# One 128-row offset product per pair, late weight integers on ScalarE, and softmax row sums in PSUM

**Profiler page.** The page is one execution under the profiler, slowest core; times in us unless marked ns, Lnnn a source line. Parts: engine busy times, 40 slices in busy tenths (PEclk is TensorE's granted clock), DMA queues, the critical chain, the costliest instruction groups (busy, mean ns, idle before and its releaser), DMA issues.

```text
span 447.8 us, 7542 instructions
## 1 busy us (share of the span) xinstructions
PE 273.3 (61%) x1924; PEld 136.7 (31%) x1924; DVE 400.0 (89%) x1294; ACT 343.5 (77%) x797; POOL 146.1 (33%) x322
## 2 busy tenths in 40 slices
PE   6778988987777733233323323189997787266461
PEld 4544434443222210000000000053343675142361
DVE  5878998878799999999999999949986988988987
ACT  2699976888999937999999999946766846548233
POOL 2400000001000003999999999980000005530020
PEclk9999999999555555555555555579999999588687
DMA  7700000000454431899899989693001300000002
GB/s 266 176 0 1 1 0 1 25 23 26 187 187 183 169 127 38 187 189 212 199 201 210 202 193 201 129 207 57 1 1 40 122 0 2 1 0 0 1 0 96
DMA packets 84250, 43.26 MB, mean 97 GB/s; under 512 B 69095, under 2 KB 74487, under 8 KB 84090
## 3 DMA queue, kind: packets, MB, share of 16 engines
q1 hardware_dynamic: 82650, 42.69, 37.5%
q10 hardware_dynamic: 1568, 0.21, 0.3%
HBM read 7.75 MB, written 1.58 MB: 21 GB/s over the span
## 4 chain that ended last, share of the span: by engine, by line
DVE 33%; ACT 30%; PE 20%; issue 14%; ACTq 2%; DMA 1%; DVEq 0%; SPq 0%
ACT mem L980 21%; PE ps L476 19%; DVE d_max L1110 5%; DVE mem L1107 4%; DVE mem L1277 3%; DVE mem L1528 3%; ACT mem L910 2%; ACT mem L946 2%; DVE m L1671 2%; DVE m L1672 2%; ACTq L980 1%; DMA mem<-in_x 1%; DVE mem L1535 1%; ACT mem L926 1%; DVE m L1110 1%
## 5 line engine op out<-in xcount | busy, mean ns | idle before, releaser
L476 PE MATMUL ps<-mem 64*128 64x256 bf16 (+5 forms) x1188 | 174.3, 346 | 104.0 <-DVE row_max L1362 80.0
L980 ACT ACTIVATE mem<-mem,neg_max 128x256 f32<-128x256 int16 x256 | 125.8, 493 | 8.1 <-DVE neg_max L1106 8.1
L476 PEld LDWEIGHTS ps<-mem 64*128 64x128 bf16 (+3 forms) x1188 | 67.0, 116 | 191.1 <-DVE row_max L1362 108.6
L1362 DVE CUSTOM_DVE_ANT_0 mem<-ps,fold,c 128x256 int16<-128x256 f32 x256 | 110.8, 470 | 0.3 <-DVE fold L1107 0.2
L432 POOL TENSOR_SCALAR mem<-mem,r_now 128x256 int16<-128x256 f32 x176 | 81.4, 482 | 72.7 <-DVE r_now L1106 72.6
L476 PE MATMUL ps<-minus,ones_bf 128*128 128x256 bf16 x383 | 58.5, 301 | 33.3 <-ACT mem L980 9.3
L476 PEld LDWEIGHTS ps<-minus,ones_bf 128*128 128x128 bf16 x383 | 41.0, 108 | 55.0 <-ACT mem L946 11.7
L1277 DVE TENSOR_TENSOR mem<-mem 128x1024 bf16<-128x1024 bf16 x78 | 50.0, 682 | 4.0 <-ACT mem L910 3.0
L980 ACT ACTIVATION_READ_ACCUMULATOR mem<-mem,neg_max x256 | 47.9, 187 | 0.0
L926 ACT ACTIVATE mem<-ps 128x1024 bf16<-128x1024 f32 x48 | 45.4, 1036 | 2.0 <-PE ps L476 1.0
L1110 DVE TENSOR_REDUCE d_max<-ps 128x1 f32<-128x1024 f32 (+1 forms) x33 | 37.8, 1150 | 3.1 <-PE ps L476 3.0
(11 more groups left out here) (209 smaller groups left out, 364.6 us busy)
## 6 DMA issues: line engine op xcount, KB each, us to landing
mem<-mem SPq DMA_DIRECT2D x64, 256.0 KB, 2.3
mem<-in_L_attn_w_qkv SPq DMA_DIRECT2D x1, 1536.0 KB, 8.6
mem<-in_x SPq DMA_DIRECT2D x4, 256.0 KB, 4.5
mem<-in_x SPq DMA_DIRECT2D x1, 1024.0 KB, 5.6
out<-mem SPq DMA_DIRECT2D x4, 256.0 KB, 2.2
xattn_matrix<-mem SPq DMA_DIRECT2D x1, 512.0 KB
mem<-in_L_attn_w_out SPq DMA_DIRECT2D x1, 512.0 KB, 4.5
mem<-in_L_ffn_W SPq DMA_DIRECT2D x2, 256.0 KB, 4.7
```

What stands on the lines that cost most here:

```text
L476: return te.matmul(o_, l_, r_, start=start, stop=stop)
L980: ins = sc.activation(e_ring[:, u % 4, pos], y_ring[:, u % 4, pos], ACT.Exp, scale=scale_reg, bias=neg_max[:, u % 4, pos:pos + 1], accum_o ...
L1362: ins = ve.tensor_tensor_reduce(y_ring[:, slot, pos], ps[:, 2 * slot + pos // 2, (pos % 2) * N:(pos % 2 + 1) * N], shift, col("g_dots"), - ...
```

**Timings so far.**

| what | value |
|---|---|
| time, median of 3 runs | 450.24 us (449.84 to 450.70) |
| the profiled execution's own time | 449.56 us |
| its span | 447.8 us |
| busy: DVE, ACT, PE, POOL | 400.0, 343.5, 273.3, 146.1 us |
| DVE, ACT, POOL busy in the 60 us from 220 to 280 | 59.39, 60.00, 55.94 us |
| PE, DVE, ACT busy in the 20 us from 310 to 330 | 20.00, 19.09, 13.79 us |
| granted clock of TensorE in those two stretches | 0.50, 1.00 |

**Task.**

```python
B, N, D = 8, 256, 128; HEADS, DIM_HEAD = 16, 64
qkv = fq_floor(fq_floor(h) @ fq_round(w_qkv)); q, k, v = split(qkv)
dots = fq_floor(einsum('bhnd,bhmd->bhnm', q, k) * temp)
attn = fq_floor(softmax(dots, axis=-1))      # one scale for the whole tensor
out = einsum('bhnm,bhmd->bhnd', attn, v)
out = fq_floor(fq_floor(out) @ fq_round(w_out))
# later: x -> xattn -> ffn, whose W1 and W2 become integers round(w / (max|w| / 127))
```

**Modification.** Five things change. (1) A new tensor v_sums has the sums over V's rows: TensorE forms them in PSUM bank 3 with 32 matmuls of 512 columns, placed after the last score units and ahead of the fillers that keep the clock up; ACT copies them to bf16 and DVE writes the remainder to rows 32 to 63, so that one matmul with a 128-row operand replaces the two offset matmuls of each pair. (2) ACT turns w_out, w1 and w2 into integers after its eviction 7, DVE no longer does; the casts that follow, the transposes and their evictions stand later. (3) The exponential's row sums go to PSUM banks 6 and 7, one for even and one for odd groups, and the ring of score units has three places where it had four. (4) The row maximum isn't rounded any more, so L1384 is gone, and the negation stands two codes instructions into the next unit; the first two units have a negation each. (5) The smallest row sum is reduced ahead of the last reciprocal. The filler matmuls are twice as many, of half the columns.

```diff
@@ TensorE
             def keep_clock(n, bank):
-                for _ in range(n):
-                    mm(ps[:, bank, 0:N], ones_bf[:], minus[:])
+                for _ in range(2 * n):
+                    mm(ps[:, bank, 0:P], ones_bf[:], ones_bf[:])
...
-            with pe.Fori(0, B) as b:
-                for u in range(DOT_UNITS):
...
-                    pe.wait_ge(sem("y_ready_u"), b * DOT_UNITS + u + 1)
-                    dots_unit(u, u % DOT_RING).then_inc(sem("dots_codes_unit"), 1)
-            pe.wait_ge(sem("exp_done"), B * DOT_UNITS + 2)
-            keep_clock(26, 1)
-            across(0, diag, 1)
-            keep_clock(18, 1)
-            pe.wait_ge(sem("attn_scale"), 1)
+            for unit in range(B * DOT_UNITS):
...
+                pe.wait_ge(sem("y_ready_u"), unit + 2)
+                dots_unit(u, unit % CODE_RING).then_inc(sem("dots_codes_unit"), 1)
...
+            pe.wait_ge(sem("y_ready_u"), B * DOT_UNITS + 2)
+            for row in range(2 * B):
+                b, half = row // 2, row % 2
+                for mc in range(2):
+                    last = mm(ps[:, 3, :], pick[:, 15 - row:143 - row],
+                              v_codes[:, 2 * b + mc, half * BANK:(half + 1) * BANK],
+                              row == 0 and mc == 0, row == 2 * B - 1 and mc == 1)
+            last.then_inc(sem("sums_ps"), 1)
+            pe.wait_ge(sem("exp_done"), B * DOT_UNITS + 2)
+            keep_clock(24, 2)
+            across(0, diag, 1)
+            keep_clock(20, 2)
+            pe.wait_ge(sem("attn_scale"), 1)
+            pe.wait_ge(sem("v_sums"), 1)
...
-                    for mc in range(2):
-                        mm(ps[:, bank, cols], v_codes[:, 2 * b + mc, pair * P:(pair + 1) * P], minus[:],
-                           mc == 0, False)
+                    row = 2 * b + pair // 4
+                    mm(ps[:, bank, cols], v_sums[:, (pair % 4) * P:(pair % 4 + 1) * P],
+                       minus[:, row:row + 1].to_broadcast((P, N)), True, False)
...
-                if grp == 23:
+                if grp == 27:
                     pe.wait_ge(sem("mlp_codes"), 1)
...
@@ ScalarE
-                    if u % 2 == 0:
-                        act.wait_ge(sem("neg_max"), b * 4 + u // 2 + 1)
-                    act.wait_ge(sem("fine"), unit + 1)
+                    act.wait_ge(sem("neg_max"), unit + 1)
+                    act.wait_ge(sem("fine"), unit + 1)
+                    if u % 2 == 0:
+                        act.wait_ge(sem("row_inv"), b * GROUPS + u // 2 + 1)
...
-                                            accum_out=row_sums[:, bass.ds(unit * 4 + pos, 1)])
+                                            accum_out=ps[:, bank, bass.ds(b * 16 + u // 4 * 8 + u % 2 * 4 + pos, 1)])
...
+            act.wait_ge(sem("sums_ps"), 2)
+            sc.activation(v_sums, ps[:, 3, :], ACT.Copy).then_inc(sem("sums_kept"), 1)
+
+            def late_integers():
...
+                sc.activation(w_out_i.rearrange("p j d -> p (j d)"), w_out_f.rearrange("p j d -> p (j d)"), ACT.Copy,
+                              scale=i4[:, 3:4]).then_inc(sem("w_out_i"), 1)
+                sc.activation(w1_i.rearrange("p j d -> p (j d)"), w1_f.rearrange("p j d -> p (j d)"), ACT.Copy,
+                              scale=i2w[:, 0:1]).then_inc(sem("mlp_i"), 1)
+                sc.activation(w2_i, w2_f, ACT.Copy, scale=i2w[:, 1:2]).then_inc(sem("mlp_i"), 1)
...
-                if nth == 12:
+                if nth == 7:
+                    late_integers()
+                if nth == 14:
                     act.wait_ge(sem("mlp_T_ps"), 1)
...
@@ VectorE
             def step(grp, half, new, old):
-                dve.wait_ge(sem("y_ready_u"), 2 * grp + 6)
                 if new:
                     dve.wait_ge(sem("dots_codes_unit"), 2 * grp + 4 + 2 * STAGES)
-                ts(row_code[:, half], row_max[:, half], WHOLE, -WHOLE, ALU.add, ALU.add).then_inc(sem("row_code"), 1)
-                if new:
                     if old:
                         dve.wait_ge(sem("exp_done"), 2 * grp + 3)
-                    codes(2 * grp + 2, 1 - half, 0, (0,))
-                dve.wait_ge(sem("row_code"), grp + 1)
-                ts(neg_max[:, 2 * half:2 * half + 2].rearrange("p u h -> p (u h)"), row_code[:, half],
-                   col("ns_dots"), None, ALU.mult).then_inc(sem("neg_max"), 1)
+                    codes(2 * grp + 2, (0, 1))
+                dve.wait_ge(sem("y_ready_u"), 2 * grp + 6)
+                ts(neg_max[:, 2 * half:2 * half + 2].rearrange("p u h -> p (u h)"), row_max[:, half],
+                   col("ns_dots"), None, ALU.mult).then_inc(sem("neg_max"), 2)
...
-            for k in range(2):
-                codes(k, 0, k, (0, 1, 2, 3))
-            step(0, 0, True, False)
+            codes(0, (0, 1, 2, 3))
+            codes(1, (0,))
+            minus_max(0)
+            codes(1, (1, 2, 3))
...
+            dve.wait_ge(sem("exp_done"), B * DOT_UNITS + 4)
+            link(ve.tensor_reduce(col("m"), ps[:, SUM_BANK:SUM_BANK + 2, 0:4 * groups], AX.XY, ALU.min))
+            link(ve.reciprocal(col("m"), col("m")))
+            across_send(col("m"), 1, diag, 1)
             row_reciprocal(groups - 1, 1)
             row_scale(groups - 1, 1)
-            dve.wait_ge(sem("exp_done"), B * DOT_UNITS + 4)
-            link(ve.tensor_reduce(col("m"), row_sums[:], AX.X, ALU.min))
...
+            dve.wait_ge(sem("sums_kept"), 2)
+            ve.tensor_tensor(v_sums[32:64], ps[32:64, 3, :], v_sums[32:64], ALU.subtract).then_inc(sem("v_sums"), 1)
+            across_take(1, 0, col("x"))
...
-                    ts(w_out_i, w_out_f, i4[:, 3:4], None, ALU.mult).then_inc(sem("w_out_i"), 1)
...
-                    ts(w1_i, w1_f, i2w[:, 0:1], None, ALU.mult).then_inc(sem("mlp_i"), 1)
...
-                    ts(w2_i, w2_f, i2w[:, 1:2], None, ALU.mult).then_inc(sem("mlp_i"), 1)
```

More of the change, by code:

```diff
@@ L183, in decoder_layer @@
         ident_b = sb("ident_b", [P, P], BF16)
-        minus = sb("minus", [P, N], BF16)
+        pick = sb("pick", [P, 143], BF16)
+        minus = sb("minus", [P, 2 * B], BF16)
         ones_b = sb("ones_b", [3, P], BF16)
@@ L196, in decoder_layer @@
                      bv_fine[:].bitcast(I16).rearrange("p (u n) -> p u n", n=UNIT)]
-        bk_sel = sb("bk_sel", [B, B, D])
+        bk_wide = sb("bk_wide", [P, B * D])
+        bk_sel = bk_wide[0:B].rearrange("p (b d) -> p b d", d=D)
+        v_sums = bk_wide[:].bitcast(BF16)[:, 0:BANK]
         bkv = sb("bkv", [B, 2, D])
@@ L204, in decoder_layer @@
         mask = sb("mask", [P, D])
-        row_code = sb("row_code", [P, 2, 8])
         fine_c = sb("fine_c", [P, 4])
@@ L210, in decoder_layer @@
         neg_max = sb("neg_max", [P, 4, 4])
-        row_sums = sb("row_sums", [P, B * GROUPS * 8])
+        SUM_BANK = 6
         stats = at(199, [TILES, 6], F32)
@@ L262, in decoder_layer @@
         DOT_RING = 4
+        CODE_RING = 3
         LN_TURN = {"ln1": 0, "ln2": 1, "ln4": 2, "ln3": 0}
@@ L371, in _ @@
             pl.memset(ones_bf[:], 1.0)
-            pl.memset(minus[:], -OFFSET)
             pl.memset(ident[:], 0.0)
@@ L407, in _ @@
             pl.tensor_tensor(col("temp_raw"), col("p"), col("2k"), ALU.mult).then_inc(sem("temp_raw"), 1)
+            link(pl.memset(pick[:], 0.0))
+            pl.memset(pick[:, 15:16], 1.0)
+            pl.memset(pick[:, 47:48], 1.0)
+            link(pl.memset(minus[:], 0.0))
+            link(pl.affine_select(out=minus[:], in_=minus[:], compare_op=ALU.not_equal, fill=-OFFSET,
+                                  base=0, pattern=[[-1, 2 * B]], channel_multiplier=1))
+            pl.affine_select(out=minus[:], in_=minus[:], compare_op=ALU.not_equal, fill=-OFFSET,
+                             base=-32, pattern=[[-1, 2 * B]], channel_multiplier=1).then_inc(sem("ctx_ones"), 1)
             pool.wait_ge(sem("xbv_ready"), 1)
@@ L540, in sums_of_ctx @@
                 mm(ps[0:B, 7, D:2 * D], cs_col, xw_T[:, 1], True, False)
-                mm(ps[0:B, 7, D:2 * D], s512[:], bkv[0:1, 1], False, True).then_inc(sem("cs_r2_ps"), 1)
+                mm(ps[0:B, 7, D:2 * D], s512[:], bkv[0:1, 1], False, True).then_inc(sem("sums_ps"), 1)
             def a1_main(half, b):
@@ L564, in ctx_work @@
                 if n == 36:
-                    pe.wait_ge(sem("cs_r2"), 1)
+                    pe.wait_ge(sem("sums_kept"), 1)
                     a1_bias(0)
@@ L697, in _ @@
             across_bf(7)
-            with pe.Fori(0, B) as b:
-                for u in range(DOT_UNITS):
-                    if u % 2 == 0:
-                        pe.wait_ge(sem(f"staged_codes{u // 2}"), b * 16 + 16)
-                    pe.wait_ge(sem("y_ready_u"), b * DOT_UNITS + u + 1)
-                    dots_unit(u, u % DOT_RING).then_inc(sem("dots_codes_unit"), 1)
-            pe.wait_ge(sem("exp_done"), B * DOT_UNITS + 2)
-            keep_clock(26, 1)
-            across(0, diag, 1)
-            keep_clock(18, 1)
-            pe.wait_ge(sem("attn_scale"), 1)
```

(94 more changed lines are left out.)

2 lines of the change are left out of this document (removed).

**After the run.** Faster: a run takes 1.7% less time than it did.

The changed kernel takes 442.56 us (440.63 to 443.31, three runs) against 450.24 us before: ratio 0.983, 95% interval 0.981 to 0.985. Measured again beside other kernels, unchanged, it took 444.16 us (443.32 to 444.65), ratio 0.985, interval 0.983 to 0.987. So the gain is some 6 to 8 us. The profiled execution has a span of 441.6 us, 6.2 us less than the one before.

A forecast was written before the change was run, and what follows sets the result against it. The prediction took ACT as full in the softmax pass and TensorE in the attention-times-V pass. Its terms, 1.8 + 4 + 5.2 - 2.8 = 8.2 us less, gave 442.0 us, range 435.5 to 447.5.

The forecast's parts named there:

- one offset matmul less per pair: Attention-times-V pass: one of six matmuls goes, 0.11 us for each of 64 pairs, 7.1 us; booked at 5.2 us.
- the discount: Attention-times-V pass: 5.2 us booked of 7.1, since DVE becomes the limit, though it loses about 2 us of integers.
- The earlier start: Softmax pass: first negation after five codes instructions instead of nine, so ACT starts some 1.8 us earlier; booked in full.
- The cheaper read: Softmax pass: accumulator read writing to PSUM takes an estimated 15 ns off each step, about 4 us over 256.
- The cap I named: Softmax pass: POOL (GpSimd), busy 55.94 of 60 us, caps the gain at some 7 us.
- close behind: Softmax pass: DVE, with 256 codes instructions of 470 ns, overlapped, is close behind the full ACT.
- The first rival of the forecast: Softmax pass: three-place ring makes DVE wait for scores; part of a slower case of about 452 us, chance slower 0.06.
- The products: Before the scale: 32 matmuls take about 9 us, end 1.5 us after the last exponential, delay the pass about 2.8 us.

**Why the prediction was right, and where its steps missed.**

The forecast was 442.0 us (435.5 to 447.5), as a sum of four terms: 1.8 us from an earlier start of the exponentials, 4 us from a cheaper accumulator read (the instruction that writes out each exponential's row sum), 5.2 us from one offset matmul less per pair, and 2.8 us lost to the new products. The kernel took 442.56 us, and 444.16 us when measured again, against 450.24 us. The direction and the total were right, but the closeness of the total is partly luck: the softmax stretch, booked at 5.8 us less, became only 3.2 and 1.0 us shorter in two profiles, the way to the attention-times-V pass, booked at 2.8 us more, became only 1.1 and 0.8 us longer, and a part booked at nothing became 1.3 and 0.5 us longer.

The main cause of the measured outcome is the attention-times-V pass. TensorE is full there, and a pair of heads takes 0.55 us with one offset matmul of 128 rows instead of 0.66 us with two, so the pass fell from 43.7 to 38.3 us. Less the 1.1 us that the way to it grew, that is 4.3 of the 6.2 us between the two profiles. With the two offset matmuls put back and the products for the sums over V taken out, the pass was 44.9 us and the kernel took 446.55 us. Of some 7 us (64 times 0.11) I booked 5.2; 5.4 came. The reason given for the discount was only half right: VectorE was to become the limit and be helped by giving its weight integers to ScalarE. TensorE stayed the limit with 1.3 us of idle time, nearly all of it waits for VectorE. With the integers back on VectorE the pass took 37.6 us and the kernel 443.94 us, beside 444.16 us: no gain from that part of the change is shown.

The earlier start is the step that failed. The sum takes it in full: the first negation comes after five codes instructions instead of nine, so ScalarE starts 1.8 us earlier. It did, 2.47 us after the first codes instruction instead of 4.29. But only the first two units have a negation each. The third unit's stands behind 18 codes instructions, where it stood behind 17 before, and ScalarE, starting sooner, waited 1.51 us for it. The ninth exponential started 0.26 us earlier than before and not 1.8. The sum left this wait out, and it ate the rest. With the row sums back in SBUF, so that the read cost what it had cost before, the whole softmax stretch was 129.93 against 130.17 us.

The cheaper read was mis-sized in both its parts. I booked 15 ns for each of 256 exponentials; the step fell from 0.49 to 0.45 us, 41 ns, which is 10.5 us. The PSUM target caused it: with the sums back in an SBUF tensor the step was 0.49 us again and the kernel took 446.36 us, 2.2 to 3.8 us more, so a part of the 10.5 us arrived, near the 4 us booked. The softmax stretch was 129.93 us in that kernel, and 125.65 to 129.15 us in five profiles with the read into PSUM. The cap I named, GpSimd's 55.94 busy us of 60, was not the one that held; it leaves 3.66 us for a group instead of 3.93, so some 8 us and not 7 over 32 groups. VectorE's small SBUF-to-SBUF instructions wait while GpSimd runs: the one that scales the reciprocals took 387 ns in the mean where it took 166, the negation up to 2.06 us. With the rounding gone and ScalarE faster, GpSimd pauses less (57.31 busy us of 60 in one profile, where it was 55.94), and these instructions fall into its runs. I had called VectorE "close behind" and gave its small instructions no price at all. With the reciprocals in PSUM, so that the scaling reads no SBUF, the same instruction took 155 ns, a group 3.70 instead of 3.85 us in the mean, and the kernel 438.60 us. The group tells more than the 155 ns, for in two kernels with the reciprocals still in SBUF the instruction happened to take 169 ns while the negation waited, at 3.80 us for a group. With them in PSUM GpSimd is nearly full (59.31 of 60 us) and the cap is almost reached. The first rival of the forecast, a ring of three places that makes VectorE wait for scores, did not show: VectorE was busy for 60.00 of 60 us.

The products cost less than booked. I had them start 7.5 us ahead of the last exponential's end and end 1.5 us after it; they started 8.8 us ahead, took 8.9 us and ended 0.1 us after it. The stretch to the first matmul grew by 1.1 us (4.16 to 5.28), not 2.8. Without the products it was 3.71 us, so they cost 1.6 us in that profile. The rest of the change, of which the smallest sum reduced ahead of the last reciprocal is one part, would then give 0.45 us back; no run separates it.

One thing wasn't in the sum: the part ahead of the softmax pass, where the fillers changed, took 0.1 to 1.5 us longer in the profiles. The granted clock of TensorE fell to half (0.50 from 74.2 to 77.4 us in one profile) in two places in some executions. The fall between 10 and 20 us delayed VectorE by at most 0.2 us and stood with fillers of the old width too. The fall between 60 and 80 us delayed it by 0.5 to 1.4 us. It stood in five of six profiles with the narrow fillers and in neither of two with fillers of the old width, so the narrow fillers are suspected; that they cause it is not shown.

**What to carry to other kernels.**

When an engine is made to start sooner, follow its inputs past the first one: the second or third may come no sooner than before, and then the gain is lost in a wait. When the limiting engine of a balanced loop gets faster, look at the small instructions of the next engine that share something with a third one: their durations in the old trace were measured between the other's runs, and they can grow when its pauses shrink. Where a small VectorE instruction waits beside a busy GpSimd, try to let it read PSUM; here the kernel became 4.0 to 5.6 us faster, and its softmax stretch 2.5 to 6.0 us shorter. A constant correction matmul in a TensorE-bound pass is worth folding into one operand, if its preparation fits ahead of a scale that all engines await.

**What the runs showed of the hardware that was not expected.**

An accumulator read of ScalarE that writes to PSUM and not to SBUF lets the next exponential start 0.04 us sooner (0.45 against 0.49 us for 256 elements), though its recorded duration (184 against 187 ns in the mean) shows nothing of it. A VectorE instruction of 8 float32 columns from SBUF to SBUF took up to 2.06 us beside a running GpSimd, where it takes 0.22 us alone; it waited through about four of GpSimd's 0.46 us instructions in a row, and not just to the end of one. And the same program showed different patterns of such waits in two executions, with 2 us between their softmax stretches.
